# Graph network kernel: finishes by diagonals, a deeper ring, and two loads moved

### Which function is being tuned?

```python
def L0(x):                      # residual block of graph convolutions
    h = graph_conv(silu(dual_gn(x, ...)), row, col, etype, conv1_w)
    h = graph_conv(silu(dual_gn(h, ...)), row, col, etype, conv2_w)
    return h + x
def graph_conv(x, row, col, etype, W):      # mean per (row, type), then a product
    s = segment_sum(x[col], row * 7 + etype); cnt = ...
    return (s / maximum(cnt, 1)).reshape(N, 7 * C) @ W
def gat(x, src, dst, W, a_src, a_dst, b):   # edges plus one loop per node
    h = (x @ W).reshape(n, heads, out_c)
    e = leaky_relu(s[src] + d[dst], 0.2)    # s, d: h times a_src, a_dst
    alpha = softmax of e over the edges of each dst
    return segment_sum(h[src] * alpha, dst) + b
x = layernorm(x + L0(x))
x = layernorm(x + gat(relu(gat(x, 8 heads)), 1 head))   # gat is asked of 50,000 nodes,
                                                        # of which 3,125 have data
```

### Which lines change?

Five parts. The first convolution's gathers get a ring of 48 row buffers in place of 32, and TensorE's loop there is written out. 12 of 25 columns of codes are scattered in place of 6 of 13; they are loaded back ahead of the last store of features, and `decode` converts them before it waits for TensorE. The second load of x goes in twelve pieces of two blocks and a last one, each released by the progress of the second convolution; the unused rows are blanked by ScalarE. In the middle finish VectorE multiplies the own rows in place of GpSimd, one block at a time, and ScalarE alone takes the projection out of PSUM. In the last finish ScalarE makes a diagonal matrix of the own weights for each block, TensorE sums the accumulator (times identity) and the own rows (times the diagonal) in PSUM, and VectorE reads that; ScalarE normalises in one pass, scale and shift together, and only one head's weights are worked out.

```diff
--- before.py
+++ after.py
...
 DEEP = 64
+AHEAD = 48
 SPANS_C = -(-CHUNKS // P)
...
 SLOTS8 = 8
-SCATTERED = [c for c in range(USED - 1) if c * 6 % 13 < 6]
+SCATTERED = [c for c in range(USED - 1) if c * 12 % 25 < 12]
 SPREAD = [c for c in range(USED) if c not in SCATTERED]
...
-    def decode(self, v, S, step, rest, scattered=None):
+    def decode(self, v, S, step, rest, scattered, placed):
...
         ci, cj, cf, cg = T.ti[:, 0:CHUNKS], T.tj[:, 0:CHUNKS], T.lo[:, 0:CHUNKS], T.hi[:, 0:CHUNKS]
-        step(v.tensor_copy(cf, T.p_lo[:, 0:CHUNKS]))
-        step(v.scalar_tensor_tensor(cf, T.p_hi[:, 0:CHUNKS], 2048.0, cf, ALU.mult, ALU.add))
-        if scattered:
-            tile, loaded = scattered
-            v.wait_ge(loaded, 16)
-            step(v.tensor_copy(cg, tile[:, :]))
-            step(v.tensor_tensor(cf, cf, cg, ALU.add))
+        tile, loaded = scattered
+        v.wait_ge(loaded, 16)
+        step(v.tensor_copy(T.pos[:, :], tile[:, :]))
+        v.wait_ge(T.moved, placed)
+        step(v.scalar_tensor_tensor(cf, T.p_hi[:, 0:CHUNKS], 2048.0, T.pos[:, :], ALU.mult, ALU.add))
+        step(v.tensor_tensor(cf, cf, T.p_lo[:, 0:CHUNKS], ALU.add))
         step(v.tensor_copy(ci, cf))
...
     hot_ready, added, done, cleared = sem(name + "hot"), sem(name + "added"), sem(name + "done"), sem(name + "cleared")
-    arrived = [sem(f"{name}arrived{u}") for u in range(RING)]
+    arrived = [sem(f"{name}arrived{u}") for u in range(AHEAD)]
     with ExitStack() as ctx:
         hot = ctx.enter_context(nc.sbuf_tensor(name + "hots", [P, PAIR, P], FP32))
-        rows = ctx.enter_context(nc.sbuf_tensor(name + "rows", [P, RING, CH], FP32))
+        rows = ctx.enter_context(nc.sbuf_tensor(name + "rows", [P, AHEAD, CH], FP32))
         T = TypeWeights(nc, ctx, sem, name + "t_", E, counts)
...
                 for c in range(CHUNKS):
-                    if c % GRP == 0 and c >= RING:
-                        pool.wait_ge(done, c + GRP)
-                    pool.indirect_dma_start(rows[:, c % RING, :], None, table,
-                                            bass.IndirectOffsetOnAxis(ap=E.take[:, c:c + 1], axis=0)).then_inc(arrived[c % RING], 16)
+                    if c % GRP == 0 and c >= AHEAD:
+                        pool.wait_ge(done, c + GRP + RING - AHEAD)
+                    pool.indirect_dma_start(rows[:, c % AHEAD, :], None, table,
+                                            bass.IndirectOffsetOnAxis(ap=E.take[:, c:c + 1], axis=0)).then_inc(arrived[c % AHEAD], 16)
...
                 T.begin_tensor(pe, S)
-                with pe.Fori(0, CHUNKS // RING) as i:
-                    for u in range(RING):
-                        g = u // G4
-                        if u % G4 == 0:
-                            T.tensor(pe, S, None, i * 2 + (u // HALF + 2), g, True)
-                        pe.wait_ge(hot_ready, i * RING + (u + 1))
-                        pe.wait_ge(added, i * RING + (u + 1))
-                        pe.wait_ge(arrived[u], i * 16 + 16)
-                        pe.matmul(banks[u % len(banks)][:, 0:CH], hot[:, u % PAIR, :], rows[:, u, :], start=True, stop=True).then_inc(done, 1)
-                        if u % G4 == G4 - 1:
-                            T.tensor(pe, S, i * 8 + (g + 8), i * 2 + (u // HALF + 2), g, False)
+                for c in range(CHUNKS):
+                    i, u = divmod(c, RING)
+                    g = u // G4
+                    if u % G4 == 0:
+                        T.tensor(pe, S, None, i * 2 + (u // HALF + 2), g, True)
+                    pe.wait_ge(hot_ready, c + 1)
+                    pe.wait_ge(added, c + 1)
+                    pe.wait_ge(arrived[c % AHEAD], 16 * (c // AHEAD + 1))
+                    pe.matmul(banks[u % len(banks)][:, 0:CH], hot[:, u % PAIR, :], rows[:, c % AHEAD, :], start=True, stop=True).then_inc(done, 1)
+                    if u % G4 == G4 - 1:
+                        T.tensor(pe, S, i * 8 + (g + 8), i * 2 + (u // HALF + 2), g, False)
...
                 for b in range(BLOCKS):
+                    if b == BLOCKS - 1:
+                        sp.wait_ge(scattered, 16 * len(SCATTERED))
+                        sp.dma_start(scattered_i[:, :], sorted_codes.rearrange("(p c) a -> p (c a)", c=CHUNKS)).then_inc(brought, 16)
                     sp.wait_ge(out, (b + 1) * NQ)
                     sp.dma_start(out_rows[b * P:(b + 1) * P, :, :], y[b % U][:, :].rearrange("p (t c) -> p t c", t=TYPES)).then_inc(stored[b % U], 16)
-                sp.wait_ge(scattered, 16 * len(SCATTERED))
-                sp.dma_start(scattered_i[:, :], sorted_codes.rearrange("(p c) a -> p (c a)", c=CHUNKS)).then_inc(brought, 16)
                 sp.wait_ge(brought, 16)
...
                         E.spread_column(v, S, c, m % SLOTS8).then_inc(E.spread, 1)
-                v.wait_ge(E.moved, len(SPREAD) + 1)
                 step = Chain(v, E.own)
+                E.decode(v, S, step, conv_decode(S, E), (scattered_i, brought), len(SPREAD) + 1)
                 v.tensor_copy(counts[:, :, :], p_bins[:, 0:BINS].rearrange("p (b t) -> p b t", t=TYPES))
-                E.decode(v, S, step, conv_decode(S, E), (scattered_i, brought))
...
-def weigh_self(v, step, A, total, empty, weighed):
-    others, myself = A[:, :, CH:CH + HEADS], A[:, :, CH + HEADS:]
-    step(v.tensor_tensor(total[:, :, :], others, myself, ALU.add))
-    step(v.tensor_scalar(empty[:, :, :], total[:, :, :], 0.0, None, ALU.is_equal))
-    v.tensor_tensor(myself, myself, empty[:, :, :], ALU.add).then_inc(weighed, 1)
-    step(v.scalar_tensor_tensor(total[:, :, :], total[:, :, :], 1e-16, empty[:, :, :], ALU.add, ALU.add))
-    step(v.reciprocal(total[:, :, :], total[:, :, :]))
+def weigh_self(v, step, A, total, empty, weighed, heads, soon):
+    others, myself = A[:, :, CH:CH + heads], A[:, :, CH + HEADS:CH + HEADS + heads]
+    total, empty = total[:, :, 0:heads], empty[:, :, 0:heads]
+    step(v.tensor_tensor(total, others, myself, ALU.add))
+    step(v.tensor_scalar(empty, total, 0.0, None, ALU.is_equal))
+    v.tensor_tensor(myself, myself, empty, ALU.add).then_inc(weighed, 1)
+    step(v.scalar_tensor_tensor(total, total, 1e-16, empty, ALU.add, ALU.add))
+    step(v.reciprocal(total[:, 0:soon], total[:, 0:soon]))
...
-    AHEAD = 3
+    SOON = 2
     own, weighed, scaled, ready, bias_loaded, bias_turned, bias_kept = (
...
         def on_vector(b):
-            return b % F.U < 2
+            return False
...
-            @block.gpsimd
-            def _(pool):
-                pool.wait_ge(weighed, 1)
-                for a, z in SPANS:
-                    part = per_head(h[:, a:z, 0:CH])
-                    pool.tensor_tensor(part, part, wide(myself[:, a:z, :]), ALU.mult).then_inc(scaled, 1)
             @block.vector
...
-                def take(b):
-                    v.wait_ge(F.made, b + 1)
-                    v.tensor_copy(h[:, b, 0:W], F.p_h[b % F.BANKS][:, :]).then_inc(F.made_out_v, 1)
+                def scale(b):
+                    part = per_head(h[:, b:b + 1, 0:CH])
+                    v.tensor_tensor(part, part, wide(myself[:, b:b + 1, :]), ALU.mult).then_inc(scaled, 1)
                 def finish(b):
-                    for n, (a, z) in enumerate(SPANS):
-                        if b == a:
-                            v.wait_ge(scaled, n + 1)
+                    v.wait_ge(scaled, b + 1)
                     step(v.tensor_tensor(result[:, b, :], result[:, b, :], h[:, b, 0:CH], ALU.add))
...
                     v.tensor_tensor(part, part, wide(total[:, b:b + 1, :]), ALU.mult).then_inc(ready, 1)
-                weigh_self(v, step, A, total, empty, weighed)
-                for b in range(BLOCKS + AHEAD):
-                    if b < BLOCKS:
-                        finish(b)
-                    if b >= AHEAD and on_vector(b - AHEAD):
-                        take(b - AHEAD)
-                v.wait_ge(F.made_out, sum(1 for b in range(BLOCKS) if not on_vector(b)))
-                v.wait_ge(F.made_out_v, sum(1 for b in range(BLOCKS) if on_vector(b)))
+                weigh_self(v, step, A, total, empty, weighed, HEADS, SOON)
+                v.wait_ge(weighed, 1)
+                scale(0)
+                for b in range(BLOCKS):
+                    if b + 1 < BLOCKS:
+                        scale(b + 1)
+                    if b == SOON - 1:
+                        step(v.reciprocal(total[:, SOON:, :], total[:, SOON:, :]))
+                    finish(b)
+                v.wait_ge(F.made_out, BLOCKS)
                 F.own_logits(v, step)
...
-    own, weighed, noted, rooted, lowered, normed, normed_v, stored = (
-        sem(name + n) for n in ("own", "weighed", "noted", "rooted", "lowered", "normed", "normed_v", "stored"))
+    TURNS = 4
+    own, weighed, cut, made, mixed, noted, rooted, normed, normed_v, stored = (
+        sem(name + n) for n in ("own", "weighed", "cut", "made", "mixed", "noted", "rooted", "normed", "normed_v", "stored"))
     FINAL = len(LAST_SPANS) - 1
...
```

(54 more changed lines are left out.)

### What did one profiled run look like?

One profiled execution on the slowest core, in us unless ns is written; L12 is line 12 of the kernel. 1 busy time (PEld: TensorE's weight loads), 2 busy tenths in 40 slices (PEclk: granted clock), 3 DMA queues, 4 the chain that ended last, 5 costly groups with the idle time before them and its releaser, 6 DMA issues. The chain is left out here.

```text
span 2765.1 us, 38075 instructions
## 1 busy us (share of the span) xinstructions
PE 2178.9 (79%) x8725; PEld 1395.3 (50%) x8725; DVE 1935.2 (70%) x6131; ACT 1037.8 (38%) x2316; POOL 1791.7 (65%) x1865
## 2 busy tenths in 40 slices
PE   6999756676776998888977688888886688888882
PEld 3555334443434455433333566666664466666661
DVE  8999578876766437655575467777777577777777
ACT  2777530000002330000000656666661656656653
POOL 1777377777773256777776377777772477777760
PEclk7999867878787998755565777888887778887885
DMA  2323233333333564333343344444440444444431
GB/s 85 94 81 95 85 94 104 105 106 104 104 105 95 174 224 139 105 105 106 105 142 89 125 131 138 132 132 140 131 123 25 146 131 133 138 132 138 133 108 47
DMA packets 161495, 320.01 MB, mean 116 GB/s; under 512 B 35270, under 2 KB 100725, under 8 KB 161340
## 3 DMA queue, kind: packets, MB, share of 16 engines
q0 software_dynamic: 85888, 222.25, 28.8%
q1 hardware_dynamic: 73698, 94.14, 10.2%
q10 hardware_dynamic: 1754, 1.83, 0.2%
HBM read 261.64 MB, written 56.45 MB: 115 GB/s over the span
## 5 line engine op out<-in xcount | busy, mean ns | idle before, releaser
L2025 POOL DMA_INDIRECT p_rows<-node_table,by_dst_take x832 | 790.7, 950 | 342.5 <-issue 247.0
L2240 PE MATMUL p_bank<-p_rows,p_hots 128*128 128x272 f32 x1664 | 601.4, 504 | 70.8 <-DVE p_rows L2065 69.0
L2056 DVE TENSOR_TENSOR acc<-acc,p_bank 128x272 f32 x832 | 358.5, 431 | 253.7 <-PE p_bank L2240 119.6
L872 POOL DMA_INDIRECT a_rows<-feature_table,by_src_take x416 | 399.4, 960 | 169.7 <-issue 119.7
L1863 POOL DMA_INDIRECT a_rows<-feature_table,by_src_take x416 | 402.0, 966 | 158.8 <-issue 126.9
L642 DVE TENSOR_TENSOR acc<-acc,a_bank 128x256 f32 x832 | 348.8, 419 | 188.9 <-PE a_bank L1963 126.3
L2240 PEld LDWEIGHTS p_bank<-p_rows,p_hots 128*128 128x128 f32 x1664 | 369.6, 242 | 186.1 <-issue 76.3
L1963 PE MATMUL a_bank<-a_rows,a_hots 128*128 128x256 f32 x832 | 386.1, 584 | 59.0 <-DMA a_rows<-feature_table,by_src_take 20.9
L618 DVE TENSOR_SCALAR a_hots<-col,by_src_local,weight 128x128 f32<-128x128 f32 x848 | 297.4, 352 | 107.6 <-issue 67.4
L904 PE MATMUL a_bank<-a_rows,a_hots 128*128 128x256 f32 x832 | 306.8, 494 | 76.1 <-DMA a_rows<-feature_table,by_src_take 38.3
L1963 PEld LDWEIGHTS a_bank<-a_rows,a_hots 128*128 128x128 f32 x832 | 186.9, 268 | 258.4 <-DVE a_hots L618 195.2
(11 more groups left out here) (453 smaller groups left out, 2930.1 us busy)
## 6 DMA issues: line engine op xcount, KB each, us to landing
p_lists<-local_rows SPq DMA_DIRECT2D x52, 512.0 KB, 4.0
feature_table<-f_y SPq DMA_DIRECT2D x25, 896.0 KB, 4.2
feature_table<-a_y SPq DMA_DIRECT2D x25, 896.0 KB, 4.2
a_rows<-feature_table,by_src_take POOLq DMA_INDIRECT x832, 2.7
p_rows<-node_table,by_dst_take POOLq DMA_INDIRECT x832
node_table<-h SPq DMA_DIRECT2D x10, 660.0 KB
x_sb<-in_x SPq DMA_DIRECT2D x1, 3072.0 KB
sorted_codes<-code_i,dest POOLq DMA_INDIRECT x180
```

Of the source, the lines that this page charges most:

```text
L872: pool.indirect_dma_start(rows[:, c % RING, :], None, table, bass.IndirectOffsetOnAxis(ap=E.take[:, c:c + 1], axis=0)).then_inc(arrived[c ...
L2025: pool.indirect_dma_start(rows[:, c % SLOTS, 0:HROW], None, node_table, bass.IndirectOffsetOnAxis(ap=E.take[:, c:c + 1], axis=0)).then_inc ...
L2056: v.tensor_tensor(part, part, banks[c % BANKS][:, 0:ACCW], ALU.add).then_inc(added, 1)
L2240: pe.matmul(banks[c % BANKS][:, 0:ACCW], hot[:, c % SLOTS, :], rows[:, c % SLOTS, :], start=True, stop=True).then_inc(summed, 1)
```

### What were the times without the change?

| | |
|---|---|
| median of 3 runs | 2771.72 us (2765.03 to 2771.75) |
| profiled execution | 2766.93 us, span 2765.1 us |
| PE, DVE, ACT, POOL busy | 79%, 70%, 38%, 65% of the span |
| gathers of the first convolution (L872, 416) | 399.4 us busy, 960 ns each |
| gathers of the second convolution (L1863, 416) | 402.0 us busy, 966 ns each |
| second load of x (L1850) | 3072.0 KB, one transfer |

### What was expected?

The prediction took the kernel as a row of stages, each with its own limit, and priced each: 8 + 5 + 4 + 8 + 9 = 34 us off 2771.7, or 2738 us, range 2726 to 2752.

### Faster or slower?

The kernel now needs 0.72% less time.

The changed kernel takes 2744.15 us (median; 2768.1 us before in the same runs), a ratio of 0.9928 with a 95% interval of 0.9913 to 0.9943. That is 20 us less by the ratio and 24 us by the medians, where 34 us had been forecast (2738 us, range 2726 to 2752).

| stretch | before | after | difference |
|---|---|---|---|
| start to first scatter of codes | 57.5 | 58.7 | +1.2 |
| first scatter to first gather of convolution 1 | 276.8 | 268.6 | -8.2 |
| gathers of convolution 1 | 527.1 | 525.1 | -2.0 |
| from there to first gather of convolution 2 | 91.4 | 91.8 | +0.4 |
| gathers of convolution 2 | 554.8 | 554.9 | +0.1 |

The account below looks back on a forecast made before the run.

Parts of the forecast that it names:

- Middle finish: Middle finish: without GpSimd's multiplication, which slows VectorE's operations, the fast pace of later blocks holds from the start, about 8 us.
- Scattered codes loaded sooner: Before the first convolution: load ahead of the last store, conversion ahead of TensorE's end, remove about 5 us.
- Ring of 48: First convolution: a ring of 48 removes GpSimd's waits for TensorE, 8.9 us in the stage; 8 us counted.
- Second load of x in pieces: Second convolution: pieces spread out the 3 MB load, blamed for a 5.0 us issue gap; 4 us.
- Last finish: Last finish, one VectorE chain: addition to TensorE 10 us, shorter reciprocal over 1, ScalarE's load gives back 2; 9 us.
- The rival: Gathers held up by pieces of x and TensorE's written-out program: 0.1 us on each of 832, 2821 us; slower 0.03.

### Why the total came into the range and three of its terms were wrong

The main cause of the gain is the middle finish without GpSimd: 10.7 of the 22.7 us between the two profiles (47.8 to 37.1 us), and 7.0 to 8.2 of them come from a collision that is gone: VectorE's operations were held up while GpSimd multiplied. With GpSimd's multiplication put back alone, that finish took 45.3 us, and VectorE's operations of 0.42 us took 1.2 to 2.56 us again, beside GpSimd operations of 2.52 us. TensorE and ScalarE take a block every 1.14 us with or without GpSimd, so what the first blocks lose isn't made up later. Next come the sorting and features ahead of the first convolution's gathers with 8.2 us and the last finish with 4.6 us. The ring and the pieces of x gave 2 us together.

- **Middle finish, predicted 8 us from VectorE's slowed operations: right.** 10.7 us were measured; the collision has the predicted size (7.0 to 8.2 us), and 2.5 us came on top that the sum hadn't counted (copies out of PSUM that left VectorE, and a reciprocal that starts with two blocks; not separated). VectorE's three operations per block took 1.13 us, as forecast close to the pace of TensorE and ScalarE. The Trainium skill, "SBUF — State Buffer", section "SBUF: two separate sides", says that VectorE with two SBUF inputs and a GpSimd operation that reads SBUF exclude each other on a shared port for a whole instruction. The rows agree: the longest VectorE operations (2.45 to 2.56 us) have the length of a GpSimd multiplication (2.52 us), not some share more.
- **Scattered codes loaded sooner, predicted 5 us: right in kind, 3 us too small.** The load and the new order of the decoding gave 4.5 us. VectorE's wait for the codes did not go, it was 6.7 us in place of 3.5; but VectorE now comes to it while TensorE is still at its last products, and TensorE's idle time over the decoding fell from 15.7 to 11.3 us. The term left out the seven columns that went from TensorE to GpSimd. With 180 columns in place of 187 put back alone, the stretch from the first scatter to the first gather took 272.3 us in place of 268.6 to 269.7.
- **Ring of 48, predicted 8 us: wrong, 2 us.** The step that failed took the listed total of 8.9 us of GpSimd's waits for TensorE as time that a deeper ring could remove. That total was made of 22 waits, so 0.4 us on average, while every gather has a gap of 0.3 us whatever releases it. Only one wait, of 2.5 us, was longer. With the ring back at 32 (TensorE's loop still written out, x in one piece), the gathers of the first convolution took 527.1 us, against 525.1 us with 48 and 527.1 us before.
- **Second load of x in pieces, predicted 4 us: wrong, none.** The step that failed tied a 5.0 us issue gap to the 3 MB load because both are in the same stage. The gap stands right ahead of the convolution's first gather, over 430 us ahead of the load, and it is still there with the pieces (5.1 us); what makes it stays open. Two gathers near the load were long, 2.22 and 4.95 us. They are as long with the pieces, 2.22 and 5.14 us, though the last piece was asked for at 1257 us, over 120 us earlier; VectorE runs wide operations of 2.08 and 3.59 us there in both kernels. With one load again the stage took 555.8 us (554.9 with pieces, 554.8 before).
- **Last finish, predicted 9 us: half, 4.6 us.** The step that failed priced the stage by what VectorE and ScalarE have to do, and took TensorE's new sums as free. TensorE came to them after a gap of 3.2 us and then ran at a granted clock of 0.50, 1.2 GHz, from 2704 to 2706 us: 0.85 us for two matmuls in place of 0.43, so VectorE waited 4.0 us in the first five blocks. Filling the gap with unused matmuls (one execution) kept the clock at 1.00, brought these waits to 2.3 us and made the stage 2.6 us shorter. The second loss is ScalarE's order: the diagonals of the next span stand behind the final passes of an earlier one, and TensorE waits up to 2.65 us for them. Making all 25 first made the stage 1.9 us shorter. With both (one execution) the stage took 37.3 us, 8.3 us less than the 45.6 before: nearly the 9 us forecast. The Trainium skill, "TensorE: Matmul & The Clock Gate", section "What's actually happening", says that the clock follows how busy the array has been recently. The rows agree (0.50 after the gap, 1.00 with the gap filled).
- **The rival, slower gathers from TensorE's written-out program or from the pieces of x, did not happen.** The gathers kept their 946 ns median in both convolutions.

So it was in part luck that the time fell within the range (2726 to 2752 us): errors offset each other. Three terms were 14.5 us too large (6.0, 4.1 and 4.4), two were 5.9 us too small (2.7 and 3.2), and the stretches that the sum didn't name lost 2.7 us, most of it 1.2 us at the start and 1.3 us in pass 2. That makes 11.3 us, the distance from the 34 us forecast to the 22.7 us of the profiles. The starting point helped, too: the kernel before took 2768.1 us in these runs, 3.6 us less than the 2771.7 from which the forecast was subtracted. By the measured ratio 2771.7 us become 2751.7, at the very end of the range.

### What carries over to other kernels?

Divide a wait's total by its count before pricing it: if the mean is the usual gap between two instructions of that engine, there is nothing to remove. Tie a gap to its cause by its time, with a narrow window, and not by the stage that both are in. When work moves to TensorE after a pause (3.2 us here), price its first operations at the lower clock, and look at what stands ahead of its inputs on the engine that feeds it.

### What was not expected of the hardware?

- A gather that GpSimd issues can last until a wide VectorE operation beside it ends, without any load at that time. In the changed kernel one took 5.14 us in place of 0.95 us. Timelines of GpSimd and VectorE, after:

```profile
1390.79 5.14 POOL L1877 DMA_INDIRECT a_rows<-feature_table,by_src_take  x1 [0.30 <-issue]
```

```profile
1390.30 3.59 DVE L1495 SCALAR_TENSOR_TENSOR a_seg_wide<-a_seg_node 128x3302 f32<-128x3302 f32 x1
1393.92 1.89 DVE L1496 TENSOR_SCALAR seg_reset<-a_seg_wide 128x3302 bf16<-128x3302 f32 x1
```

The gather ends at 1395.93, VectorE's second operation at 1395.81. The Trainium skill, "SBUF — State Buffer", section "SBUF: two separate sides", says that VectorE in some modes locks GpSimd out of the port through which it writes the descriptors of its transfers. The two ends, 0.12 us apart, agree. It is no accident of one profile: in all eight kernels this gather (4.67 to 5.16 us) ends 0.11 to 0.13 us after that VectorE operation. So does the longest gather of the first convolution (5.51 to 6.72 us), 0.10 to 0.13 us after a row of seven VectorE operations that takes 5.8 to 5.9 us, whether it starts before the row or after. No kernel without these operations was run, so the cause is argued and not shown.

- ScalarE's single final pass with a scale and a shift per row takes 585 ns for 128x256, against 492 and 493 ns for each of the two passes that it replaces. Overlapping as they do, five blocks take 2.56 us in place of 2.09 + 1.96 us, so merging the passes saved 37% and not half.
- TensorE's gap of 3.2 us was seen at a granted clock of 1.00; the clock fell only when it was busy again, from about 2703 us, and was back at 1.00 by 2708. This isn't so each time: with the ring at 32 and x in one piece the gap was as long, and the clock fell within it, 0.6 us before TensorE's first sum.
